# Attention outputs transposed as 9 columns a head, two tiles to a bank, and expert words read into registers ahead of the routed units

**Profiler page.** The page is one execution under the profiler, slowest core; times in us unless marked ns, Lnnn a source line. Parts: engine busy times, 40 slices in busy tenths (PEclk is TensorE's granted clock), DMA queues, the critical chain, the costliest instruction groups (busy, mean ns, idle before and its releaser), DMA issues.

```text
span 901.8 us, 24476 instructions
## 1 busy us (share of the span) xinstructions
PE 736.2 (82%) x7632; PEld 464.9 (52%) x7633; DVE 665.5 (74%) x1707; ACT 591.8 (66%) x923; POOL 617.2 (68%) x907
## 2 busy tenths in 40 slices
PE   2599989898998989998989987879899988998300
PEld 2344554444544544554445533757777777887300
DVE  5748788978899898877878874887656665665395
ACT  1478878666787876877867877444555655665346
POOL 7436567667887886877976876641766666666585
PEclk9689999988999998999988998999999999999755
DMA  6000111120120120110210107323242432433397
GB/s 239 13 25 1 48 36 37 43 66 25 50 67 26 50 64 29 61 50 29 64 47 29 43 27 232 98 82 102 84 111 65 129 101 77 116 88 89 96 255 217
DMA packets 90060, 70.20 MB, mean 78 GB/s; under 512 B 8548, under 2 KB 78438, under 8 KB 90000
## 3 DMA queue, kind: packets, MB, share of 16 engines
q1 hardware_dynamic: 70480, 43.96, 17.1%
q0 software_dynamic: 8768, 17.07, 5.7%
q10 hardware_dynamic: 10752, 8.39, 3.2%
HBM read 38.69 MB, written 31.74 MB: 78 GB/s over the span
## 4 chain that ended last, share of the span: by engine, by line
PE 47%; DVE 27%; issue 10%; ACT 7%; DMA 3%; POOL 2%; SPq 1%; DVEq 1%; ACTq 0%; POOLq 0%
PE O L730 11%; PE S L903 11%; PE S L715 7%; PE O L919 5%; PE W L689 4%; DVE prodA L1262 3%; PE W L755 3%; ACT probs L1059 3%; PE W L665 2%; DVE hid L1568 2%; DMA rows<-rows_scratch 2%; ACT hid L1191 2%; PE W L934 1%; DVE stats L1643 1%; DVE x L1345 1%
## 5 line engine op out<-in xcount | busy, mean ns | idle before, releaser
L1059 ACT ACTIVATE probs<-S 128x1024 f32<-128x1024 f32 x320 | 322.6, 1043 | 111.5 <-PE S L715 88.3
L548 POOL TENSOR_SCALAR_AFFINE_SELECT probs<-probs 128x256 f32<-128x256 f32 (+1 forms) x448 | 226.1, 534 | 121.7 <-ACT probs L1059 121.3
L623 POOL DMA_INDIRECT z_scratch<-y,rows x144 | 147.9, 1027 | 92.8 <-ACT y L1164 53.0
L730 PE MATMUL O<-probs,v_aug 128*32 128x512 f32 (+3 forms) x2048 | 179.0, 470 | 9.6 <-POOL probs L548 9.6
L263 POOL DMA_INDIRECT rows_scratch<-xrow,slot_i x128 | 130.6, 1020 | 44.1 <-issue 28.6
L715 PE MATMUL S<-qkT 32*128 32x512 f16 (+3 forms) x1024 | 139.7, 316 | 16.9 <-ACT probs L1059 9.3
L1591 DVE TENSOR_TENSOR hid<-hid 128x512 f16<-128x512 f32 x104 | 72.0, 692 | 91.7 <-ACT hid L1191 91.2
L1172 ACT ACTIVATE silu<-S 128x512 f32<-128x512 f32 x104 | 62.1, 597 | 111.1 <-PE S L903 109.3
L903 PE MATMUL S<-xT_rt,w_T 128*128 128x256 f16 x864 | 106.5, 273 | 17.1 <-DVE xT_rt L1548 8.3
L919 PE MATMUL O<-w_T,hid 128*128 (+1 forms) x1248 | 95.4, 220 | 11.6 <-DVE hid L1591 10.5
L715 PEld LDWEIGHTS S<-qkT 32*128 32x128 f16 x1024 | 39.0, 92 | 115.9 <-ACT probs L1059 42.1
(11 more groups left out here) (147 smaller groups left out, 1149.5 us busy)
## 6 DMA issues: line engine op xcount, KB each, us to landing
rows<-rows_scratch SPq DMA_DIRECT2D x72, 130.0 KB, 2.2
z<-z_scratch SPq DMA_DIRECT2D x32, 256.0 KB, 4.2
xT<-in_x_cols ACTq DMA_DIRECT2D x16, 256.0 KB, 2.8
x_in<-in_L_attn_x ACTq DMA_DIRECT2D x16, 256.0 KB, 3.1
x_scratch<-x SPq DMA_DIRECT2D x16, 256.0 KB, 2.6
x1T_scratch<-x1T SPq DMA_DIRECT2D x16, 256.0 KB, 2.2
xT_sh<-x1T_scratch SPq DMA_DIRECT2D x16, 256.0 KB, 3.1
x_in<-x_scratch SPq DMA_DIRECT2D x16, 256.0 KB, 3.6
```

The lines of the kernel that those rows point to most:

```text
L548: pool.affine_select(out=v, in_=v, compare_op=ALU.is_ge, fill=0.0, base=0, pattern=[[0, v.shape[1]], [1, P]], channel_multiplier=-1).then_ ...
L623: pool.indirect_dma_start(out=z_dram, in_=y[:, q, a, :], in_offset=None, out_offset=bass.IndirectOffsetOnAxis(ap=rows[:, q, a, P + 1:P + 2 ...
L730: mm = pe.matmul(O[g % 2][32 * j:32 * j + 32, kb * P:T], v_aug[:, par, kb, 4 * g + j, :], probs[:, g % 2, c, col:col + T - kb * P], start= ...
L1059: act.activation(probs[:, g % 2, c, :], S[(g + c) % 2][:, :], ACT.Exp, scale=-SCALE / SPLIT_UP ** 2).then_inc(s_exp, 1)
```

**Timings so far.**

- median of 3 runs: 899.58 us
- the profiled execution: 903.71 us, of which the traced span is 901.8 us
- TensorE busy: 736.2 us, 82% of the span
- VectorE / ScalarE / GpSimd busy: 665.5 / 591.8 / 617.2 us
- TensorE busy in 150 to 550 us (attention): 361.29 of 400 us, granted clock 0.94
- TensorE busy in 610 to 870 us (routed units and the sums after them): 211.38 of 260 us, granted clock 0.95
- GpSimd's scatters of routed outputs: 144, 147.9 us busy, 1027 ns each
- waits of TensorE in 150 to 550 us for VectorE's `next_slot`: 17.3 us, 6 times

**Task.**

```python
# x: 16 sequences of 512 tokens, 128 wide; 16 heads of 8; causal attention on Pluecker lines
q, k = lines(q1, q2), lines(k1, k2)                  # 6 numbers per head, unit norm
logits = einsum('bhtc,bhsc->bhts', q, k @ J6.T) * 6 ** -0.5
attn = softmax(where(causal, logits, -inf))
o = einsum('bhts,bhsd->bhtd', attn, v)               # 8 numbers per head
x = layernorm(x + o @ Wo.T + bo)
# 1 shared expert and 8 routed ones, top 2 of 8, hidden width 256
out = shared(x)
for e in range(8):
    out = out + cw[..., e:e + 1] * expert_e(x)       # cw: sigmoid scores of the two picked, else 0
x = layernorm(x + out)
```

**Modification.**

`transpose_out` no longer uses the transpose operation. It multiplies by the identity's columns 0 to 8 of each 32, so that 36 columns a group come out in place of 128, and it puts two tiles of 128 tokens into one bank (288 columns). There are two calls a batch and no wait for the reading of the first tiles. `normalise` handles two tiles with one reciprocal and one multiplication. In the routed part the 12 words are read before the last two early units, and the TensorE rounds are written out without a loop, so that each unit takes its word from a register.

```diff
--- before.py
+++ after.py
@@ -25,6 +25,7 @@
 HP = H // 4
 LINE = 6
 FEAT = 32
+OUT = 9
 HH = 2 * H
 SPLIT_UP = 1024.0
 SCALE = 6.0 ** -0.5
@@ -733,9 +734,9 @@
                 if blocks[-1] == NT - 1:
                     mm.then_inc(pv_done, 1)
 
-            def transpose_out(c, t, after):
-
-                if t == 0:
+            def transpose_out(c, h, after):
+
+                if h == 0:
                     pe.wait_ge(o_read, HP * (c + 1))
 
                     pe.wait_ge(pts_read, 2 * (c + 3) if after else 2 * NB)
@@ -743,17 +744,17 @@
                         pe.wait_ge(rank_read, NB - 1)
                     elif not (isinstance(c, int) and c < 2):
                         pe.wait_ge(rank_read, c)
-                elif t == 1:
-                    if after:
-                        pe.wait_ge(val_read, c + 3)
-                    else:
-                        pe.wait_ge(featT_read, HP * NB)
-                        pe.wait_ge(y_read, c)
-                elif t > 1:
-                    pe.wait_ge(outT_read, NT * c + t - 1)
-                for g in range(HP):
-                    mm = pe.transpose(W[(t + 1) % 2][:, g * P:(g + 1) * P], oT_raw[:, g, t * P:(t + 1) * P], ident[:, :])
-                mm.then_inc(outT_full, 1)
+                elif after:
+                    pe.wait_ge(val_read, c + 3)
+                else:
+                    pe.wait_ge(featT_read, HP * NB)
+                    pe.wait_ge(y_read, c)
+                w = W[(h + 1) % 2][:, 0:2 * HP * 4 * OUT].rearrange("p (t g j n) -> p t g j n", t=2, g=HP, j=4)
+                for t in range(2):
+                    for g in range(HP):
+                        mm = pe.matmul(w[:, t, g], oT_raw[:, g, (2 * h + t) * P:(2 * h + t + 1) * P],
+                                       ident[:, :].rearrange("p (j n) -> p j n", j=4)[:, :, 0:OUT], start=True, stop=True)
+                mm.then_inc(outT_full, 2)
 
             def transpose_o(c):
                 pe.wait_ge(outT_read, NT * (c + 1))
@@ -786,7 +787,7 @@
                 pe.wait_ge(rank_read, ranked + 1)
                 pe.wait_ge(logit_read, read)
                 if not last:
-                    pe.wait_ge(outT_read, NT * (c + 1) + 3)
+                    pe.wait_ge(outT_read, NT * (c + 1) + 2)
                 halves = xrow[:, par, :, 0, 0:P].bitcast(FP16)
                 w = W1[:, :].bitcast(FP16).rearrange("p (s n) -> p s n", s=2)
                 for s in range(2):
@@ -845,11 +846,9 @@
                 logits(1, 0)
                 if not first:
                     transpose_out(b - 1, 0, not last)
-                    transpose_out(b - 1, 1, not last)
                 logits(1, 1)
                 if not first:
-                    transpose_out(b - 1, 2, not last)
-                    transpose_out(b - 1, 3, not last)
+                    transpose_out(b - 1, 1, not last)
                 logits(1, 2)
                 weigh(b, par, 0, (0,))
                 logits(1, 3)
@@ -934,9 +933,6 @@
                         mm = pe.transpose(w[:, s, a * P:(a + 1) * P], src, ident16[:, :])
                 mm.then_inc(xT2_full, 1)
 
-            def experts_of(turn):
-                return pe.value_load(turn_experts[0:1, bass.ds(turn, 1)], min_val=0, max_val=NE ** TURN - 1)
-
             def expert_of(experts, r):
                 return (experts >> (NE.bit_length() - 1) * r) & NE - 1
 
@@ -955,7 +951,7 @@
                 if early_at(i, p) or is_shared(p):
                     e = SHARED
                 else:
-                    e = expert_of(turn["before" if p % (TURN + 1) == TURN - 1 else "now"], slot_at(p) % TURN)
+                    e = expert_of(turns[number_at(i, p) // TURN], slot_at(p) % TURN)
                 down(unit_at(i, p), p, e)
 
             def columns_of(slot, half):
@@ -982,13 +978,8 @@
                 q, n, u = slot_at(p), number_at(i, p), unit_at(i, p)
                 if not (isinstance(n, int) and n == NRT - 1):
                     transposes(n + 1, (q + 1) % NRING, i if q + 1 < NRING else i + 1)
-                if p % (TURN + 1) == 0:
-                    t = 2 * i + p // (TURN + 1)
-                    if not (isinstance(t, int) and t == 0):
-                        turn["before"] = experts_of(t - 1)
-                    turn["now"] = experts_of(t)
                 pe.wait_ge(xT2_read, n + 1)
-                gate_up(u, p, xT_rt[:, q % 2], expert_of(turn["now"], q % TURN))
+                gate_up(u, p, xT_rt[:, q % 2], expert_of(turns[n // TURN], q % TURN))
                 down_at(*back(i, p, 2))
 
             def shared(i, p):
@@ -996,7 +987,6 @@
                 pe.wait_ge(sh_in[MID_SLOT], 32 * (i + 1 + EARLY // SLOTS))
                 gate_up(unit_at(i, p), p, columns_of(MID_SLOT, j), SHARED)
                 down_at(*back(i, p, 2))
-            turn = {}
             pe.wait_ge(w_lo, NX)
             transpose_x1(NB - 2, 0, NB - 3, NB - 2, True)
             gate_up_early(0)
@@ -1004,9 +994,9 @@
             ranks(NB - 3, NB - 1)
             weigh(NB - 1, 1, 3, (0, 1, 2, 3))
             gate_up_early(1)
-            for t in range(NT):
-                transpose_out(NB - 1, t, False)
-            pe.wait_ge(outT_read, NT * NB - 1)
+            for h in range(2):
+                transpose_out(NB - 1, h, False)
+            pe.wait_ge(outT_read, NT * NB - 2)
             ranks(NB - 2)
             transpose_o(NB - 1)
             early(2)
@@ -1019,12 +1009,17 @@
             for m in (7, 8, 9):
                 early(m)
             ranks(NB - 1)
-            for m in range(10, EARLY):
+            for m in range(10, EARLY - 2):
                 early(m)
             pe.wait_ge(table_done, 1)
+            turns = [pe.value_load(turn_experts[0:1, t:t + 1], min_val=0, max_val=NE ** TURN - 1)
+                     for t in range(NRT // TURN)]
+            for m in (EARLY - 2, EARLY - 1):
+                early(m)
             transposes(0, 0, 0)
-            over_rounds(pe, routed, shared)
-            turn["before"] = turn["now"]
+            for i in range(ROUNDS):
+                for p in range(ROUND):
+                    (shared if is_shared(p) else routed)(i, p)
             pe.wait_ge(sh_in[LATE_SLOT], 32 * (1 + len(range(LATE_SLOT, EARLY // 2, SLOTS // 2))))
             for j in range(LATE):
                 gate_up(late_at(j), j, columns_of(LATE_SLOT, j), SHARED)
@@ -1309,15 +1304,15 @@
                 dve.tensor_copy(qkT[:, par, g, :, :].rearrange("p s n -> p (s n)"),
                                 W[(g + 1) % 2][:, :].bitcast(FP16)).then_inc(featT_read, 1)
 
-            def normalise(c, t):
-
-                dve.wait_ge(outT_full, NT * c + t + 1)
-
-                w = W[(t + 1) % 2][:, :].rearrange("p (h n) -> p h n", n=32)
-                chain(dve.reciprocal(rden[:, t, :].rearrange("p (h o) -> p h o", o=1), w[:, :, DH:DH + 1]))
-                dve.tensor_tensor(o_tok[:, t, :].rearrange("p (h d) -> p h d", d=DH), w[:, :, 0:DH],
-                                  spread(rden[:, t, :].rearrange("p (h o) -> p h o", o=1), 2, DH), ALU.mult)\
-                    .then_inc(outT_read, 1)
+            def normalise(c, h):
+
+                dve.wait_ge(outT_full, NT * c + 2 * h + 2)
+
+                w = W[(h + 1) % 2][:, 0:2 * H * OUT].rearrange("p (n o) -> p n o", o=OUT)
+                r = rden[:, 2 * h:2 * h + 2, :].rearrange("p t (h o) -> p (t h) o", o=1)
+                chain(dve.reciprocal(r, w[:, :, DH:DH + 1]))
+                dve.tensor_tensor(o_tok[:, 2 * h:2 * h + 2, :].rearrange("p t (h d) -> p (t h) d", d=DH), w[:, :, 0:DH],
+                                  spread(r, 2, DH), ALU.mult).then_inc(outT_read, 2)
 
             def residual(c, par):
 
@@ -1441,14 +1436,12 @@
 
                 if not first:
                     normalise(b - 1, 0)
-                    normalise(b - 1, 1)
                 if not last:
                     subtract_terms(b + 1)
                 if not last:
                     square_lines()
                 if not first:
-                    normalise(b - 1, 2)
-                    normalise(b - 1, 3)
+                    normalise(b - 1, 1)
                 if not last:
                     sum_squares()
                 if routes(b):
@@ -1488,7 +1481,7 @@
                                              in1=w_T[:, e, 0].rearrange("p k n -> p (k n)"), op0=ALU.mult,
                                              op1=ALU.subtract).then_inc(w_lo, 1)
 
-            per = 4 + (4 + 9 + 2) + 2 + 1 + 13 + 3
+            per = 2 + (4 + 9 + 2) + 2 + 1 + 13 + 3
             base[0] = count[0]
             body(0, 0, True, False)
             for b in range(1, PEEL):
@@ -1592,8 +1585,8 @@
                     .then_inc(lo_done, 1)
 
             early(0)
-            for t in range(NT):
-                normalise(NB - 1, t)
+            for h in range(2):
+                normalise(NB - 1, h)
             slots(NB - 2, 0)
             early(1)
             early(2)
```

**Predicted.** The prediction took TensorE to bound both attention and the routed units. From 899.6 us it took 11.5 us for the expert words and 3 us for attention, giving 885 us, with a range of 874 to 897 us.

**Outcome.** Run time went up by 2.9%.

The kernel takes 929.93 us in the median (919.87 to 950.76, 10 runs) against 900.63 us before (893.02 to 914.72, 10 runs). The ratio is 1.0288, with a 95% interval of 1.023 to 1.0346: slower, where 885 us was forecast. Some executions of one kernel fall in a slower state; medians here are over all runs, and ratios with their intervals over the runs outside that state.

A forecast was written before the change was run, and what follows sets the result against it.

The forecast's parts named there:

- 11.5 us from the expert words: Routed and early units: 17 us of holes saved, less 5.5 us for the twelve reads gathered in one place.
- 3 us from attention: Attention: 0.2 us a batch counted as gain, since most batches wait for ScalarE, GpSimd or the routing chain.
- The gap at each turn of the routed units comes from reading the words; seventeen microseconds go.: Routed units: TensorE's holes put down to the reads; eleven turns at about 1.45 us and one at 1.08 us.
- One word costs 1.08 us and two some 0.4 us more, so the twelve reads stand some 5.5 us in one place.: Ahead of the last two early units: twelve reads cost 1.1 + 11 x 0.4 = 5.5 us.
- A product is two instructions with a weight load each.: Attention on TensorE: each float32 product costs two instructions, so sixteen products of 36 columns become 32 instructions.
- If each is held by its load at some 0.06 us, a batch pays 1.9 us against 1.8 us.: Attention on TensorE: 32 short instructions at an estimated 0.06 us take 1.9 us, against 1.8 us before.
- Most batches wait for others, so attention gains 3 us.: Attention: most batches wait for ScalarE, GpSimd or the routing chain, so only 0.2 us a batch is gained.
- VectorE's saving: Attention: VectorE goes from four pairs of 0.26 and 0.29 us to two of 0.28 and 0.42 us, 0.7 us less a batch.
- The way that the forecast named to a slower kernel, 917 us: Attention products held 0.14 us an instruction, reads 1.1 us each, half of 43 us hidden; slower by over 2%: 0.05.

**Why the prediction was wrong.**

The main cause of the slower kernel is the attention part: it turned each float32 transpose, one instruction, into a float32 product of two instructions, and a product costs nearly the same with 36 columns as with 128. With the attention part alone the kernel took 945.75 us, where the kernel before took 896.71 us beside it: 49.0 us. The loss has two parts:

- **Time of the products, 27 to 35 us.** With the transposes replaced by products of all 128 columns and nothing else changed, the kernel took 929.32 us against 902.55 us before (931.95 against 896.71 us in another comparison), at the clock of before (0.94 in attention, 0.93 before).
- **Clock, about 24 us.** With the same products cut to the 9 used columns of 32, it took 953.01 us, 23.7 us more, and the granted clock in attention fell to 0.88. More of the stretch is spent at 1.2 GHz in place of 2.4 GHz, and everything on TensorE pays: weighing products that were not touched went from 651 to 724 ns. The narrow products with two tiles to a bank, as in the change, had much the same low clock (0.87) but lay only 13.8 us above the products of 128 columns beside them (945.75 and 931.95 us). Whether the two-tile order gives the difference back was not settled.

The words read ahead won a part back. The whole change took 929.93 us, 29.3 us more than the kernel before beside it, where its attention part alone lost 49.0 us. In the traces reading the words ahead and writing the rounds out make the routed units 21.9 us shorter and the early units 12.0 us longer.

The forecast was 885 us (874 to 897), with 11.5 us from the expert words and 3 us from attention; 929.93 us were measured. Point by point:

- *The gap at each turn of the routed units comes from reading the words; seventeen microseconds go.* Right in the main, and somewhat low. The routed units went from 228.2 to 207.7 us, 20.5 us: 15.0 us of idle time, and 5.5 us of busy time that the forecast didn't count. The reads and the loop went together, so that their shares are not separated.
- *One word costs 1.08 us and two some 0.4 us more, so the twelve reads stand some 5.5 us in one place.* The rows were misread, and the sum came out low. The hole of 1.08 us was that of the second turn, where two words are read, as at the two other holes it was compared with. The eleven holes with two words were 1.06 to 1.73 us, 14.7 us together, and the seven of them that don't start a looped round averaged 1.16 us, 0.6 us a word. The twelve reads stood 7.32 us, also 0.6 us a word, and the next unit ran at half clock (2.71 us where 1.47 is usual) behind this idle time. With the words' part alone the early units were 9.8 us longer and the routed ones 21.3 us shorter: 11.5 us net in the trace. That this is the figure of the forecast is luck in part, as both of its terms were too low. The medians, 891.19 against 896.71 us, are too spread to confirm more than that it isn't slower.
- *A product is two instructions with a weight load each.* Right: 512 instructions in place of 256. The Trainium skill, in "FP8 and Floating Point Precision", section "TensorE Precision Notes", says that true float32 takes four passes through the array. How these passes lie in the two instructions no row here shows. The Trainium skill also notes, in "TensorE: Matmul & The Clock Gate", section "Terms", that the transpose mode makes float32 four times faster. The trace bears out the direction, not the factor: 0.13 us for a transpose, 0.24 us for a product.
- *If each is held by its load at some 0.06 us, a batch pays 1.9 us against 1.8 us.* **This step failed.** Each instruction took 0.119 us, 3.8 us a batch, where sixteen transposes take 2.1 us. The 0.06 us came from no row. The nearest one, eight float32 instructions of 128 columns in 1.14 us, gave up to 0.14 us each, and I took it that fewer columns would shorten it. They hardly do: 0.119 us with 36 columns, 0.124 us with 128. The load fits as what holds it: the median float32 weight load took 192 ns in the products and 141 ns in the transposes, at either width of the products, while a float16 load took 98 ns. The Trainium skill, in "TensorE: Matmul & The Clock Gate", section "Weight-path perf modes — Fast Weight Load (FWL) and DoubleRow", says that the fast weight load is for types other than float32, and the durations agree. That the load and nothing else holds the rate was not isolated.
- *Most batches wait for others, so attention gains 3 us.* Failed as well. Hardly anything of the longer products was hidden: 16 batches at 1.7 us are 27 us, and 26.8 and 35.2 us were measured with the products of 128 columns, while TensorE's idle time in attention went only from 45.8 to 43.7 us. VectorE's saving was real but small, about 0.6 us a batch for the two-tile operations (0.36 and 0.42 us, twice); the forecast's own figures give 0.8 us, not the 0.7 us that it states. TensorE was what the stretch waited for.
- *The clock.* The forecast held it constant. It was the other large part of the loss. The way that the forecast named to a slower kernel, 917 us, had the float32 product at 0.14 us an instruction, near the truth, but hid half of it behind waits and left the clock out.

**What to carry to other kernels.**

Before a transpose is replaced by a product with part of the identity, count instructions and weight loads, not columns: for float32 the product was two instructions at 0.12 us where the transpose was one at 0.13 us, and 36 columns cost nearly what 128 did. Look at the granted clock around a change that makes TensorE stream less: here the engine was busy without a gap and still lost its clock, and untouched work behind it paid. Reads of registers that stop TensorE are worth gathering where they can be gathered, but try them where the engine is idle anyway, since here one long gap cost clock behind it.

**What the runs showed of the hardware that was not expected.**

- TensorE was busy without a gap from 251.5 to 262 us, and yet its clock fell while it ran narrow float32 products: 0.67 from 253.6 to 256.8 us, then 0.55 under the weighing products behind them. With 128 columns in the same place it stayed at 1.00, and over the whole attention stage at 0.94. The Trainium skill, in "TensorE: Matmul & The Clock Gate", section "Part 1: The HAM clock gate", ties the clock to how busy the array has been. By the traces it isn't the busy share of the profile that tells: TensorE was busy for 497.71 of 534.70 us in the slower kernel, and for 464.86 of 508.60 us in the faster.
- Dead streams of 512 columns between the narrow products kept the clock at 1.00 where no long wait of TensorE stood before them, and did not keep it up at a wait of 1.16 to 4.09 us. Over the whole attention stage it rose only from 0.87 to 0.89, and the kernel became 17.3 us slower (963.03 against 945.75 us).
- Reading twelve words into TensorE's registers stood 7.32 us, 0.6 us a word. A read of two words within the routed units cost the same by the word: 1.16 us in the mean of the seven holes that don't start a looped round.
